# Layer normalisations as two-scalar operations on GpSimd, their reciprocals in ScalarE's logarithm, and a new order at the opening and the passage of a cross-attention and feed-forward kernel

### Which function is being tuned?

```python
def xattn(x, c):                         # x is layer-normalised
    q = x @ Wq.T + bq ; kv = c @ Wkv.T + bkv ; k, v = kv[..., 0], kv[..., 1]
    q = rms_norm(q, q_gamma); k = rms_norm(k, k_gamma)      # per head, over 8 values
    attn = softmax(einsum('bhnd,bhmd->bhnm', q, k) / sqrt(8))
    return einsum('bhnm,bhmd->bhnd', attn, v)

def ffn(x):                              # x is layer-normalised
    h = fix(x @ w1 + b1)                 # fix: round to multiples of 1/256
    h = fix(fix(piecewise_linear_gelu(fix(h))))
    return fix(h @ w2 + b2)

x = x + xattn(layernorm(x), ctx)
return x + ffn(layernorm(x))
```

### What was edited?

The three VectorE and ScalarE pieces of the second layer norm (the offset, and a tile each) and GpSimd's separate subtraction and multiplication of the first become one operation of two scalars a tile, all on GpSimd. In most steps the power on GpSimd goes: the variances become four more columns of the logarithm and exponential that ScalarE takes for q and k anyway. The copy of the shifts moves from VectorE to GpSimd. In the opening the splitting of the biases moves behind the first steps, the first three steps add the bias of k by a product with a row of ones, two warming products and the blanking of two v buffers by ScalarE go (GpSimd clears them), and the weights of the feed-forward part are loaded in steps 3 to 5. In the passage the first hidden products come two attention stages earlier.

```diff
 (GpSimd)
-            def centre(out, x, mean, n, done):
-                return g.tensor_tensor(out[:, :, 0:DIM - 1], x.rearrange(...)[:, :, 0:DIM - 1], mean.to_broadcast(...), ALU.subtract)
-            def scale(out, by, n, done):
-                return g.tensor_tensor(out[:, :, 0:DIM - 1], out[:, :, 0:DIM - 1], by.unsqueeze(2).to_broadcast(...), ALU.mult)
+            def unit(out, x, mean, by, done):
+                g.tensor_scalar(out[:, 0:DIM - 1], x[:, 0:DIM - 1], mean, by, ALU.subtract, ALU.mult).then_inc(S[done], 1)
             def norms(i):
...
-                g.tensor_tensor(rs[:, cols], var_eps[:, cols], minus_half[:, cols], ALU.pow).then_inc(S["ln_rstd"], 1)
-                if first:
-                    scale(xn[:], rs[:, 0:2], 2, "xn_ready")
+                if with_rms(i):                      # 1 <= i <= STEPS - 3
+                    rs = rms_inv[:, 4 * HEADS:RC]
+                    wait(pool, "ms_logged", i + 2)
+                    g.tensor_scalar(ms[:, 4 * HEADS + cols.start:4 * HEADS + cols.stop], st[:, cols, 2], DH / DIM, DH * (LN_EPS - RMS_EPS),
+                                    ALU.mult, ALU.add).then_inc(S["ln_var"], 1)
+                    if first:
+                        wait(pool, "in_t", i + 3)
+                    pool.wait_ge(S["rms_ready"], i + 3)
+                else:
+                    ...                              # variance and power on GpSimd, as before
+                for t in range(2):
+                    if first:
+                        unit(xn[:, t, :], x_all[:, tok(i + 3, t, 2)], st[:, t, 1:2], rs[:, t:t + 1], "xn_ready")
+                for t in range(2):
+                    if second:
+                        unit(xn2_all[:, tok(i - 3, t, 2)], x_all[:, tok(i - 3, t, 2)], st[:, 2 + t, 1:2], rs[:, 2 + t:3 + t], "xn2_ready")
             def step(i):
-                if runs(i - 3, STEPS):
+                if runs(i - 3, STEPS) and i < STEPS - 2:
                     residual(i - 3)
-                if runs(i + 3, STEPS):
-                    centre_x(i + 3)
                 if runs(i + 1, STEPS):
+                    shift(i + 1)
                     lows(i + 1)
+                if runs(i - 3, STEPS) and i >= STEPS - 2:
+                    residual(i - 3)
                 norms(i)
 (ScalarE)
             def rms(s):
                 wait(act, "ms_ready", s + 1)
+                cols = 4 * HEADS
+                if with_rms(s - 2):
+                    cols = RC if s >= 5 else RC - 2
+                    wait(act, "ln_var", s + 2)
-                a.activation(ms_ln[:], ms[:], ACT.Ln, ...)
+                a.activation(ms_ln[:, 0:cols], ms[:, 0:cols], ACT.Ln, ...)
...
-                if runs(i - 4, STEPS):
-                    norm_x2(i - 4)
 (VectorE, a step)
-                v.tensor_copy(slot(s % 2, 0, 3)[:, :, 0]..., minus_max[...]...).then_inc(S["shift_ready"], 1)
...
-                    offset_x2(i - 4)
-                    norm_x2(i - 4, 0)
 (VectorE, opening)
-            for stage in range(5):
-                bias_parts(slice(0, B_END), stage, "b_ready")
...
             step(-2)
             step(-1)
-            dve.wait_ge(S["ffw_loaded"], 16 * 3)
-            v.tensor_tensor(w1[:], w1[:], w1_last[:], ALU.subtract).then_inc(S["ffn_ready"], 1)
+            for stage in range(2):
+                bias_parts(slice(0, B_END), stage, "b_ready")
+            step(0)
+            for stage in range(2, 5):
+                bias_parts(slice(0, B_END), stage, "b_ready")
 (VectorE, feed-forward groups)
-                if 1 <= gr <= 2:
-                    for t in range(2):
-                        norm_x2(STEPS - 3 + gr, t)
 (TensorE, passage)
             transpose_x2(0)
-            step(STEPS - 1)
+            for t in range(2):
+                scores(STEPS - 3, t)
             ...
             hidden_first(0)
+            pv(STEPS - 4)
+            for t in range(2):
+                scores(STEPS - 2, t)
+            out_back(STEPS - 4)
             transpose_x2(1)
-            step(STEPS)
             hidden_first(1)
+            pv(STEPS - 3)
+            for t in range(2):
+                scores(STEPS - 1, t)
+            out_back(STEPS - 3)
+            pv(STEPS - 2)
             ...
 (loads on SyncE)
-            for dst, src in ((w1[:], w1_d), (w1_last[:], ...), (w2[:], w2_v)):
-                sp.dma_start(dst, src).then_inc(S["ffw_loaded"], 16)
+                if s == 3: ... w1    if s == 4: ... w1_last    if s == 5: ... w2
```

More of the change, by code:

```diff
@@ L63 @@
 LOWEST_SHIFT = -60000.0
+RC = 4 * HEADS + 4
 LN_EPS = 1e-5
@@ L79, in xattn_ffn, with with_rms @@
     w2_v = w2_d.rearrange("(c p) d -> p c d", p=P)
+    def with_rms(i):
+        return 1 <= i <= STEPS - 3
     def runs(n, count):
@@ L123, in xattn_ffn @@
         b_parts = sb("b_parts", [P, B_END], F16)
+        one_row = sb("one_row", [1, P])
         x_all = sb("x_all", [P, TOKENS])
@@ L137, in xattn_ffn @@
         qk_sq = sb("qk_sq", [P, 2, 2, DIM])
-        ms = sb("ms", [P, 4 * HEADS])
-        ms_ln = sb("ms_ln", [P, 4 * HEADS])
-        rms_inv = sb("rms_inv", [P, 4 * HEADS])
+        ms = sb("ms", [P, RC])
+        ms_ln = sb("ms_ln", [P, RC])
+        rms_inv = sb("rms_inv", [P, RC])
         qk_hat = sb("qk_hat", [P, 2, 2, DIM])
@@ L225, in xattn_ffn, with guarded @@
         SAFE_BITS = int(np.float32((SAFE_SCORE / DH) ** 2).view(np.int32))
-        def guarded(eng, tile_stages):
+        def guarded(eng, tile_stages, before=None):
             eng.wait_ge(S["bound_sq_ready"], 1)
@@ L231, in guarded @@
             with eng.If(bits > SAFE_BITS):
+                if before is not None:
+                    before()
                 with eng.Fori(0, TILES) as t:
@@ L256, in _ @@
             load_x(0)
+            load_c(0, 0)
             for dst, src in ((gq_rep[:], gq_d), (gk_rep[:], gk_d)):
                 sp.dma_start(dst, src.unsqueeze(0).to_broadcast([P, DH])).then_inc(S["gammas_loaded"], 16)
-            load_c(0, 0)
-            sp.dma_start(bkv_rep[:], bkv_d.unsqueeze(0).to_broadcast([P, 2 * DIM])).then_inc(S["small_loaded"], 16)
+            sp.dma_start(bkv_rep[:], bkv_d.unsqueeze(0).to_broadcast([P, 2 * DIM])).then_inc(S["bkv_loaded"], 16)
             load_x(1)
-            sp.dma_start(b_rows[:, B_2:B_END], b2_d.unsqueeze(0).to_broadcast([BR, DIM])).then_inc(S["small_loaded"], 16)
             load_c(1, 1)
+            sp.dma_start(b_rows[:, B_2:B_END], b2_d.unsqueeze(0).to_broadcast([BR, DIM])).then_inc(S["b2_loaded"], 16)
             load_x(2)
             load_x(3)
-            for dst, src in ((w1[:], w1_d), (w1_last[:], w1_d[DIM - 1:DIM, :].to_broadcast([P, FF])), (w2[:], w2_v)):
-                sp.dma_start(dst, src).then_inc(S["ffw_loaded"], 16)
             def guard(t):
@@ L290, in _ @@
                     load_x(s + 4)
-                if s == 2:
+                if s == 3:
+                    sp.dma_start(w1[:], w1_d).then_inc(S["ffw_loaded"], 16)
+                if s == 4:
+                    sp.dma_start(w1_last[:], w1_d[DIM - 1:DIM, :].to_broadcast([P, FF])).then_inc(S["ffw_loaded"], 16)
+                if s == 5:
+                    sp.dma_start(w2[:], w2_v).then_inc(S["ffw_loaded"], 16)
+                if s == 9:
                     sp.wait_ge(S["ffn_ready"], 1)
@@ L316, in _ @@
             pool.wait_ge(S["consts_set"], 1)
-            def centre(out, x, mean, n, done):
-                return g.tensor_tensor(out[:, :, 0:DIM - 1], x.rearrange("p (t d) -> p t d", t=n)[:, :, 0:DIM - 1],
-                                       mean.to_broadcast([P, n, DIM - 1]), ALU.subtract).then_inc(S[done], 1)
-            def scale(out, by, n, done):
[L323 to L330, removed]
+            for k in range(2):
+                g.memset(v_blk[k][:], 0.0).then_inc(S["v_cleared"], 1)
+            pool.wait_ge(S["v_cleared"], 2)
+            pool.wait_ge(S["v_template"], 3)
+            for k in range(2):
+                g.tensor_copy(v_blk[k][:].rearrange("p b q h e -> p (b q) h e")[:, :, :, DH],
+                              v_blank[:].rearrange("p (h e) -> p h e", e=VW)[:, :, DH].unsqueeze(1).to_broadcast([P, 4 * PAIRS, 2])).then_inc(S["v_ones"], 1)
+            def unit(out, x, mean, by, done):
+                g.tensor_scalar(out[:, 0:DIM - 1], x[:, 0:DIM - 1], mean, by, ALU.subtract, ALU.mult).then_inc(S[done], 1)
             def norms(i):
@@ new lines, in norms @@
+                wait(pool, "xn2_ready", 2 * (i - 4))
+                if with_rms(i):
[7 more added lines that the diff above has]
+                else:
+                    g.tensor_scalar(var_eps[:, cols], st[:, cols, 2], 1.0 / DIM, LN_EPS, ALU.mult, ALU.add).then_inc(S["ln_var"], 1)
+                    pool.wait_ge(S["ln_var"], i + 4)
+                    g.tensor_tensor(rs[:, cols], var_eps[:, cols], minus_half[:, cols], ALU.pow).then_inc(S["ln_rstd"], 1)
+                    if first:
+                        wait(pool, "in_t", i + 3)
```

(143 more changed lines are left out.)

59 lines of the change are left out of this document (18 added, 41 removed).

### What does the profiler show before the change?

The page is one execution under the profiler, slowest core; times in us unless marked ns, Lnnn a source line. Parts: engine busy times, 40 slices in busy tenths (PEclk is TensorE's granted clock), DMA queues, the critical chain, the costliest instruction groups (busy, mean ns, idle before and its releaser), DMA issues.

```text
span 209.0 us, 7449 instructions
## 1 busy us (share of the span) xinstructions
PE 168.9 (81%) x3012; PEld 129.7 (62%) x3012; DVE 176.5 (84%) x330; ACT 140.8 (67%) x227; POOL 115.8 (55%) x136
## 2 busy tenths in 40 slices
PE   7558669988999899999898895783968898975773
PEld 2256558877788788778674662752735666543673
DVE  3666857888999999999951789989999999999992
ACT  5115587876877788788762897673847888868511
POOL 1944683786788787867471224660534455655440
PEclk9979988999999999999955999699799999999699
DMA  3362778999469579965771000001001101010103
GB/s 92 107 156 70 182 165 141 84 157 175 119 138 135 131 152 147 131 113 104 80 91 40 3 0 0 5 0 46 6 0 50 37 17 50 0 50 0 53 2 100
DMA packets 48693, 16.34 MB, mean 78 GB/s; under 512 B 34993, under 2 KB 48401, under 8 KB 48658
## 3 DMA queue, kind: packets, MB, share of 16 engines
q1 hardware_dynamic: 48098, 15.66, 40.8%
q10 hardware_dynamic: 560, 0.20, 0.4%
HBM read 5.37 MB, written 2.10 MB: 36 GB/s over the span
## 4 chain that ended last, share of the span: by engine, by line
DVE 42%; PE 21%; issue 16%; POOL 7%; ACT 7%; DMA 4%; DVEq 1%; SPq 0%; POOLq 0%; ACTq 0%
POOL y_raw L406 7%; DVE banks_p L823 5%; DVE frac L816 5%; DVE v_blk L670 4%; PE banks_p L988 4%; DVE xn_all L627 3%; DVE act_q L837 3%; DMA b_rows<-in_L_ffn_b_dram 3%; DVE qk_hat L647 3%; DVE y_raw L831 3%; DVE offset L634 3%; PE banks_p L1106 2%; PE banks_p L944 2%; DVE parts L660 2%; PE banks_p L949 2%
## 5 line engine op out<-in xcount | busy, mean ns | idle before, releaser
L406 POOL TENSOR_TENSOR y_raw<-g_lo,y_raw 128x1024 f32<-128x1024 f32 x15 | 35.4, 2361 | 36.3 <-DVE frac L816 35.4
L459 ACT ACTIVATE probs<-banks_s 128x512 f32<-128x512 f32 x64 | 36.3, 600 | 2.2 <-PE banks_s L972 1.9
L1086 PEld LDWEIGHTS banks_p<-w,act_q 128*128 128x128 f32 x224 | 30.5, 215 | 8.3 <-DVE act_q L837 7.6
L1086 PE MATMUL banks_p<-w,act_q 128*128 128x128 f32 x224 | 31.8, 303 | 3.2 <-DVE act_q L837 3.2
L1071 PE MATMUL banks_s<-x2T,w 128*128 128x512 f32 x56 | 27.0, 607 | 0.0
L541 ACT ACTIVATE banks_p<-seg,gelu_hi 128x1024 f32<-128x1024 f32 x16 | 17.9, 1118 | 12.5 <-DVE y_raw L831 12.5
L533 ACT ACTIVATE g_lo<-seg,gelu_lo 128x1024 f32<-128x1024 f32 x16 | 18.4, 1148 | 8.3 <-DVE seg L810 8.2
L988 PE MATMUL banks_p<-probs,v_blk 128*32 128x64 f32 x1024 | 19.2, 226 | 4.1 <-ACT probs L459 2.2
L363 POOL TENSOR_TENSOR x_all<-x_all,attn 128x256 f32<-128x256 f32 x16 | 12.1, 755 | 17.4 <-DVE attn L682 16.8
L988 PEld LDWEIGHTS banks_p<-probs,v_blk 128*32 128x32 f32 x1024 | 16.4, 113 | 7.9 <-ACT probs L459 6.5
L319 POOL TENSOR_TENSOR xn<-x_all,stats 128x254 f32<-128x254 f32 x16 | 14.4, 901 | 12.4 <-PE banks_p L936 8.4
(11 more groups left out here) (103 smaller groups left out, 372.8 us busy)
## 6 DMA issues: line engine op xcount, KB each, us to landing
x_all<-in_x_dram SPq DMA_DIRECT2D x16, 128.0 KB, 2.9
c_in<-in_ctx_dram SPq DMA_DIRECT2D x16, 128.0 KB, 3.4
out_dram<-x_all SPq DMA_DIRECT2D x7, 256.0 KB, 2.3
w<-in_L_ffn_w_dram SPq DMA_DIRECT2D x2, 256.0 KB, 4.0
partsT<-parts SPq DMA_TRANSPOSE x32, 3.8
w_last<-in_L_ffn_w_dram SPq DMA_DIRECT2D x1, 256.0 KB, 4.2
out_dram<-x_all SPq DMA_DIRECT2D x2, 128.0 KB, 1.9
wkv_raw<-in_L_xattn_Wkv_dram ACTq DMA_DIRECT2D x1, 128.0 KB, 2.8
```

The source lines that it names most:

```text
L406: g.tensor_tensor(y_raw[u][:], g_lo[n % 3][:], y_raw[u][:], ALU.add).then_inc(S[f"gelu{u}_done"], 1)
L459: a.activation(probs[s % 2][i][:].rearrange("p t g n -> p (t g n)"), bank_s(i), ACT.Exp).then_inc(S["probs_ready"], 1)
L1086: last = t_.matmul(out, act_q[u][:, c, P * t:P * t + P], w2[:, CH // UNITS * u + c, :], start=False, stop=(u == UNITS - 1 and t == GT - 1 ...
```

### How fast was the old version?

| | |
|---|---|
| median of 3 runs | 209.51 us (209.2 to 209.9) |
| profiled execution, its own time | 210.85 us |
| its span | 209.0 us |
| busy: PE, DVE, ACT, POOL | 168.9, 176.5, 140.8, 115.8 us |
| DVE busy from 60 to 90 us | 29.34 of 30.00 us |
| starts of two successive VectorE products of q and k (L647) on the chain | 57.12 and 62.90 us |
| granted TensorE clock 60 to 90 us; 105 to 115 us | 1.00; 0.50 |
| DVE busy from 105 to 115 us | 3.20 of 10.00 us |
| share of L627 (second layer norm on VectorE) in the chain | 3% of the span |

### Faster or slower?

The kernel now needs 7.3% more time.

The kernel became slower: 226.35 us median of 4 runs (223.98 to 228.7) against 209.35 us before, a ratio of 1.073 (95% interval 1.065 to 1.081). The profiled execution took 225.18 us, its span is 223.4 us. The predicted 197.5 us and the range of 191 to 204 us were wrong.

A forecast was written before the change was run, and what follows sets the result against it. VectorE, busy 29.34 of 30 us, was taken to bound the settled steps, with TensorE next at 5.42 us. Steps 3, opening 3, passage 2 and feed-forward 4 made 12 us, 209.5 to 197.5 us, range 191 to 204.

The forecast's parts named there:

- A step can win about 0.36 us; I take 0.25 us over 13 steps, 3 us.: Settled attention steps: VectorE loses 0.85 us of offset, TensorE's 5.42 us comes next; 3 us off over 13 steps.
- The price of the new operation: GpSimd's own normalisation in the first feed-forward groups: half of 0.61 us a tile, lowering the 5.2 us gain to 4 us.
- the strongest way to a slower time: Steps: projection, exponential, normalised input; at 0.9 us an operation about 6.6 us a step, about 212 us; slower given 0.07.
- Opening, 3 us expected: Start: VectorE's bias splitting, 3.3 us before k's first projection, goes behind the first steps; 3 us counted with later starts elsewhere.
- Passage, 2 us expected: Attention to feed-forward: first hidden product, 3.41 us, comes two stages earlier; ScalarE's last exponentials still precede the first gelu; 2 us.
- Feed-forward, 4 us expected: First feed-forward groups: two VectorE normalisations, 2.58 us a group, leave two groups, 5.2 us; less GpSimd's own tiles, 4 us.

### Why was the prediction wrong?

The main cause of the loss: both tiles of the first layer norm were scaled by two two-scalar operations on GpSimd, 1.63 us or more together, and these stood whole between ScalarE's exponential and TensorE's transposes, in a loop that runs from each step's projection to the next one's. Before, the mean had been subtracted ahead of time, and only a product of 0.61 us stood behind the reciprocal. With the second norm's tiles moved to VectorE, so that nothing else held GpSimd up, ten of the twelve settled steps took 6.54 or 6.55 us and the kernel 222.0 us; with the subtraction alone taken out of the loop again, and the exponential's wait kept, seven of the twelve took 5.59 to 5.63 us, and the kernel 210.7 us (209.4 to 210.3 us before the change). The twelve settled steps together took 69.20 us before the change, 86.87 us with it, 82.37 us with the second norm's tiles on VectorE, and 69.78 us with the subtraction out of the loop as well. So of the 17.7 us lost there some 12.6 us went to the loop and 4.5 us to GpSimd's full queue, the falls of TensorE's clock in those steps included.

Point by point:

- **"A step can win about 0.36 us; I take 0.25 us over 13 steps, 3 us."** This is the step that failed. It weighed the engines' busy time: VectorE at 29.34 of 30 us had to be relieved, and TensorE at 5.42 us was to be the next limit. VectorE was relieved (153.4 us busy in place of 176.5 us), but the next limit was a loop and a queue, and neither shows in a list of busy shares. The loop was known and left out of the sum. From the fourth to the last square, 12 steps took 86.87 us in place of 69.20 us. Even with the loop cut back to a product of 0.61 us behind the exponential, the price that I had in mind for two tiles, the twelve steps took 69.78 us: the 3 us were not there.
- **The price of the new operation.** I took a tile at half of the 0.61 us that GpSimd needed to multiply two tiles, 0.3 us. In the steps it took 0.81 us at its shortest and up to 1.34 us, mean 0.93 us. Four of them a step, with 0.72, 0.33, 1.16 and 0.20 us of other work, also filled GpSimd's queue: that is the second loop. Four of the twelve settled steps took 7.0 to 7.2 us; in three of them the logarithm waited for GpSimd's variances, and in all four the two tiles of the first norm took 2.0 us. Moving the two tiles of the second norm to VectorE ended it, and brought the kernel from 1.073 to 1.058 times the kernel before. Taking the power back to GpSimd cut the other loop only, and gave 224.4 us, 1.068 times the kernel before, which is not told apart from the change: the queue then held the step.
- **The loop had been named** as the strongest way to a slower time, with 0.9 us an operation, 6.6 us a step and about 212 us. Mechanism and step were right (6.55 us in five of the twelve). The chance of 0.07 was too low, and the time too short: its own terms add up to about 215.5 us (209.5 and 11, less 3 in the opening and 2 in the passage, with the feed-forward gain eaten) and not 212, they kept a gain in the opening that did not come, and they left out both the queue and TensorE's clock. The rows for the loop's slack were at hand, in a settled step of the kernel before (the square, the product, the transposes, the products with v):

```profile
59.68 0.60 ACT L441 ACTIVATE qk_sq<-banks_p 128x512 f32<-128x512 f32 x1
...
61.56 0.61 POOL L323 TENSOR_TENSOR xn<-xn,rstd 128x254 f32<-128x254 f32 x1
...
62.24 0.42 PE L936 MATMUL banks_p<-ident,xn 128*128 128x128 f32 x2
...
63.13 1.10 PE L988 MATMUL banks_p<-probs,v_blk 128*32 128x64 f32 x64 [0.47 <-ACT probs L459]
```

  The product ended 0.07 us before the transposes began, and behind them TensorE waited 0.47 us for ScalarE, so by these rows, an estimate, some 0.5 us could be added for nothing. The change added 1.02 us on GpSimd (1.63 in place of 0.61 us) and started it 0.28 us later, 2.16 us behind the start of the square in place of 1.88 us. From these numbers I estimate 0.8 us a step; from 5.78 to 6.55 us it was 0.77 us.
- **TensorE's clock.** It idled up to 2.2 us a step in front of the transposes, and in three of the twelve settled steps the granted clock fell (0.80 to 0.86 in the mean of these steps, 0.59 in that of 90 to 94 us, so mostly at the 1.2 GHz level); these took 8.3 to 8.7 us. In the kernel before it was 0.79 in the first settled step (30.9 to 36.4 us) and 1.00 in the eleven others. Each fall came in a step in which TensorE waited so for GpSimd, but other steps with such a wait kept 1.00, so that the wait alone brought the falls about is not shown. They were not in the sum.
- **Opening, 3 us expected.** The first square came no earlier (14.44 against 14.29 us) and the next three steps took 3.2 us longer. k's projection began 1.0 us earlier (12.19 against 13.19 us), but a product with the row of ones of 1.22 us was added behind it, and TensorE's products took nearly twice their usual time until 25 us (four in 1.2 us in place of 0.7 us). With the first norm in two operations again and two warming products put back, the fourth square came at 30.66 us, 5.2 us earlier than without them in the profiled executions, but only 0.2 us earlier than in the kernel before (30.87 us); whether the whole time falls by as much is open, since those runs spread from 206.5 to 215.7 us.
- **Passage, 2 us expected: 3.8 us.** The first hidden product took 1.96 us in place of 3.41 us and began 2.9 us behind the last square in place of 11.5 us. The first gelu difference came 15 us behind that product, after ScalarE's exponentials of the last steps (until 134.85 us), a table load, the first gelu pieces (until 138.81 us) and VectorE's own work of the last steps.
- **Feed-forward, 4 us expected: 2.9 us.** The VectorE normalisations of 2.58 us in two groups went; GpSimd's own tiles took 1.63 us or more a pair, up to 2.68 us, where I had set 0.6 us. That this is what the missing 1.1 us went to is not shown by a run.

The Trainium skill's page GPSIMD Engine Reference (section 4.1) says that elementwise work of one input runs on GpSimd at roughly line rate, and that of two inputs about half as fast as on VectorE. By that the one-input operation should have been the cheap one. The trace disagrees: at its shortest the operation took 0.81 us on GpSimd for 127 values a partition with two scalars from memory, where VectorE took 0.34 us, and GpSimd's product of two tensors took 0.61 us for 254 values.

### What carries over to other kernels?

Before two operations are merged into one, see which of them stood ahead of the wait: here the subtraction had stood outside the loop, and merging it with the product put 1 us into the loop of every step. When the busiest engine is relieved, write out the loop that returns to the same point of the next step, through every engine and every queue, before its next-busiest engine is taken as the new limit. An operation that no row shows on that engine is priced from nothing; take the loop's slack from the trace (here some 0.5 us a step) and set it against what the trace shows for the nearest operation on that engine.

### What did the runs show of the hardware?

- GpSimd's two-scalar operation took 0.81 to 1.34 us in the steps for a tile of 128x127, while VectorE's took 0.34 us in the kernel before. It was longer in company: a pair took 1.62 us at 65.23 us, almost whole before VectorE's cast to 16 bits (66.65 to 67.41 us), and 2.04 us at 66.84 us, beside it. On VectorE two tiles took 0.60 us with GpSimd idle (at 39.34 us of the kernel with all four tiles there), and 0.90 to 1.44 us in the steps with GpSimd at work beside them.
- The clock's record is not complete at the start: it shows 1.00 for the whole of 11 to 26 us after the change, where four projections took 1.22 us; the same four took 1.20 us in the stretch with a granted clock of 0.59, and 0.71 us at 1.00. That TensorE ran at its lower level in the opening is inferred from those lengths; the record does not show it.
